# Cross-attention and mixture-of-experts layer: fewer constant loads, a second load queue, and the value products in another place

## The diff under test

- Seven constant arrays (eight DMAs) become three (three DMAs): the identity with Wh, the two 256x256 weights, and the mask with the router weight, gamma and beta. The waits follow the new arrays.
- The two halves of x are issued from ScalarE's queue, ahead of its first wait; the context, in two halves, and the constants stay on SyncE's.
- The zeros of the slot table are issued right behind the constants; the two shared-expert weights come behind them.
- TensorE computes value product 0 behind the scores, value product 1 behind the gates and the first transposes of z, and 2 and 3 behind the second attend. ScalarE's copies follow that order, and value products 0 and 3 have other PSUM banks.

```diff
@@ -46,12 +46,12 @@
 ZROWS = 8
 STEPS = B + 5
 
-P_BANK, V_BANK, SCORE = (2, 3, 6, 7), (4, 5, 0, 2), (3, 6)
+P_BANK, V_BANK, SCORE = (2, 3, 6, 7), (2, 5, 0, 7), (3, 6)
 X_BANK, W_BANK = (0, 1, 0, 1), (0, 3, 0, 3)
 HALF = 4 * S
 
 
-def program(nc, x, ctxT, Wh, wg, wo, gam, bet, gw, wa, wb, wsg, wsd, cst, out):
+def program(nc, x, ctxT, idw, wgo, cst, wa, wb, wsg, wsd, out):
     f32, i32, u32 = mybir.dt.float32, mybir.dt.int32, mybir.dt.uint32
     ALU, ACT, AX = mybir.AluOpType, mybir.ActivationFunctionType, mybir.AxisListType
 
@@ -83,17 +83,17 @@
         WR = XN[:, :, :].rearrange("p b d -> p (b d)").rearrange("p (k n) -> p k n", k=KD)
         SH = XNT[:, :, :].rearrange("p k n -> p (k n)").rearrange("p (b d) -> p b d", b=B)
         YN = PT[:, :, :].rearrange("p h n -> p (h n)").rearrange("p (b d) -> p b d", b=B)
-        WH3 = sb("WH3", [128, 3 * H * HD])
+        IDW = sb("IDW", [128, 128 + 3 * H * HD])
+        IDN, WH3 = IDW[:, 0:128], IDW[:, 128:128 + 3 * H * HD]
         WH, WHT, WW = (WH3[:, j * H * HD:(j + 1) * H * HD].rearrange("p (h e) -> p h e", h=H) for j in range(3))
-        WGT = sb("WGT", [128, KD, D])
-        WOT = sb("WOT", [128, KD, D])
-        GWT = sb("GWT", [128, KD, E])
+        WGO = sb("WGO", [128, 2 * KD * D])
+        WGT, WOT = (WGO[:, j * KD * D:(j + 1) * KD * D].rearrange("p (k n) -> p k n", k=KD) for j in range(2))
         WSG = sb("WSG", [128, KD, 2 * SF])
         WSD = sb("WSD", [FC, SF // FC, D])
-        GAM = sb("GAM", [128, KD])
-        BET = sb("BET", [128, KD])
-        CST = sb("CST", [128, 512])
-        IDN, TRI, MASK = CST[:, 0:128], CST[:, 128:256], CST[:, 256:512]
+        CST = sb("CST", [128, 384 + KD * E + 2 * KD])
+        TRI, MASK = CST[:, 0:128], CST[:, 128:384]
+        GWT = CST[:, 384:384 + KD * E].rearrange("p (k n) -> p k n", k=KD)
+        GAM, BET = (CST[:, 384 + KD * E + j * KD:384 + KD * E + (j + 1) * KD] for j in range(2))
         ONE = sb("ONE", [128, 128])
         IOE = sb("IOE", [128, BLK * E])
         THR = sb("THR", [128, COLS])
@@ -168,7 +168,7 @@
         PS = ctx.enter_context(nc.psum_tensor("PS", [128, 8, 512], f32))
 
 
-        ld = {n: sem("ld_" + n) for n in ("ctx0", "ctx1", "wh", "x0", "x1", "idn", "cst", "wg", "wo", "gb", "gw", "wsg", "wsd")}
+        ld = {n: sem("ld_" + n) for n in ("ctx0", "ctx1", "idw", "x0", "x1", "cst", "wgo", "wsg", "wsd")}
         s_const, s_init = sem("s_const"), sem("s_init")
         s_wt, s_wtc, s_ww, s_wwc, s_p, s_pc, s_v, s_vc, s_xn, s_xt, s_xta, s_xtd = (
             sem(n) for n in ("s_wt", "s_wtc", "s_ww", "s_wwc", "s_p", "s_pc", "s_v", "s_vc", "s_xn", "s_xt", "s_xta", "s_xtd"))
@@ -236,31 +236,20 @@
 
         @block.sync
         def _(sp):
-            def x_in(half):
-                sp.dma_start(X[:, 4 * half:4 * half + 4, :], x[:, 4 * half:4 * half + 4, :]).then_inc(ld[f"x{half}"], 16)
-
             def ctx_in(half):
                 cols = slice(half * HALF, (half + 1) * HALF)
                 sp.dma_start(CT[:, :, cols], ctxT[:, :, cols]).then_inc(ld[f"ctx{half}"], 16)
 
-            sp.dma_start(WH, Wh).then_inc(ld["wh"], 16)
-            sp.dma_start(IDN, cst[:, 0:128]).then_inc(ld["idn"], 16)
+            sp.dma_start(IDW[:, 0:128 + H * HD], idw).then_inc(ld["idw"], 16)
             ctx_in(0)
-            x_in(0)
-            x_in(1)
             ctx_in(1)
-            sp.dma_start(CST[:, 128:512], cst[:, 128:512]).then_inc(ld["cst"], 16)
-            sp.dma_start(WGT[:], wg).then_inc(ld["wg"], 16)
-            sp.dma_start(WOT[:], wo).then_inc(ld["wo"], 16)
-            sp.dma_start(GAM[:], gam).then_inc(ld["gb"], 16)
-            sp.dma_start(BET[:], bet).then_inc(ld["gb"], 16)
-            sp.dma_start(GWT[:], gw).then_inc(ld["gw"], 16)
-            sp.dma_start(WSG[:], wsg).then_inc(ld["wsg"], 16)
-            sp.dma_start(WSD[:], wsd).then_inc(ld["wsd"], 16)
-
+            sp.dma_start(CST[:], cst).then_inc(ld["cst"], 16)
+            sp.dma_start(WGO[:], wgo).then_inc(ld["wgo"], 16)
             sp.wait_ge(s_xinit, 1)
             sp.dma_start(xs[0:128 * E, :].rearrange("(p k r) c -> p k (r c)", p=128, r=ZROWS),
                          ZROW.unsqueeze(1).to_broadcast([128, E // ZROWS, ZROWS * ROW])).then_inc(s_xinit, 16)
+            sp.dma_start(WSG[:], wsg).then_inc(ld["wsg"], 16)
+            sp.dma_start(WSD[:], wsd).then_inc(ld["wsd"], 16)
             sp.wait_ge(s_const, 1)
             for j in range(2):
                 sp.dma_start(acc[j][N:N + 128, :], ZERO[:, 0:D]).then_inc(s_init, 16)
@@ -471,28 +460,28 @@
                                                 bias=BET[:, k:k + 1], scale=GAM[:, k:k + 1])
                 last.then_inc(s_zg, 1)
 
+            for half in range(2):
+                act.dma_start(X[:, 4 * half:4 * half + 4, :], x[:, 4 * half:4 * half + 4, :]).then_inc(ld[f"x{half}"], 16)
             act.wait_ge(s_wt, 1)
             nc.scalar.copy(WHT, PS[:, 0, 0:256].rearrange("p (h e) -> p h e", h=H)).then_inc(s_wtc, 1)
             act.wait_ge(s_ww, 1)
             nc.scalar.copy(WW, PS[:, 1, 0:256].rearrange("p (h e) -> p h e", h=H)).then_inc(s_wwc, 1)
-            for j in range(2):
-                product(j)
-            value(0)
-            value(1)
-            for j in range(2, 4):
+            for j in range(4):
                 product(j)
             for g in range(2):
                 act.wait_ge(s_xt, g + 1)
                 nc.scalar.copy(XNT[:, :, g * 256:(g + 1) * 256],
                                PS[:, X_BANK[g], :].rearrange("p (k n) -> p k n", k=KD)).then_inc(s_xta, 1)
-            value(2)
-            value(3)
+            value(0)
             relu_gate(0)
             normalise(0)
             relu_gate(1)
-            act.wait_ge(ld["gb"], 32)
+            act.wait_ge(ld["cst"], 16)
             affine(0)
+            value(1)
             normalise(1)
+            value(2)
+            value(3)
             for i in range(STEPS):
                 if 0 <= i - 1 < B:
                     r = i - 1
@@ -941,8 +930,7 @@
 
             pe.wait_ge(s_init, 2)
             warm(512)
-            pe.wait_ge(ld["wh"], 16)
-            pe.wait_ge(ld["idn"], 16)
+            pe.wait_ge(ld["idw"], 16)
             for h in range(H):
                 last = tr(PS[:, 0, h * 128:(h + 1) * 128], WH[:, h, :], IDN)
             last.then_inc(s_wt, 1)
@@ -969,19 +955,20 @@
             scores(0)
             pe.wait_ge(s_xtd, 2)
             scores(1).then_inc(s_sc, 1)
-            value(2)
-            value(3)
+            value(0)
             pe.wait_ge(s_a, 1)
-            pe.wait_ge(s_vc, 2)
+            pe.wait_ge(s_vc, 1)
             attend(0)
-            pe.wait_ge(ld["wg"], 16)
-            pe.wait_ge(s_vc, 3)
+            pe.wait_ge(ld["wgo"], 16)
             gate(0)
             gate(1)
             z_rows(0)
+            value(1)
+            pe.wait_ge(s_vc, 2)
             attend(1)
-            pe.wait_ge(s_vc, 4)
-            pe.wait_ge(ld["wo"], 16)
+            pe.wait_ge(s_wrc, 1)
+            value(2)
+            value(3)
             for i in range(STEPS):
                 if 0 <= i - 2 < B:
                     k = i - 2
@@ -1021,8 +1008,6 @@
                     last.then_inc(s_wo, 1)
                 if 0 <= i - 1 < B:
                     r = i - 1
-                    if r == 0:
-                        pe.wait_ge(ld["gw"], 16)
                     pe.wait_ge(s_htc, r + 1)
                     for k in range(KD):
                         last = mm(PS[:, LOGIT, 0:E], HT[:, k, r * S:(r + 1) * S], GWT[:, k, :],
@@ -1031,6 +1016,7 @@
                 if i + 1 < B:
                     z_rows(i + 1)
                 if i == 0:
+                    pe.wait_ge(s_vc, 4)
                     attend(2)
                     attend(3)
                 if 1 <= i < 3:
...
```

More of the change, by code:

```diff
@@ L1128, in shape_constants @@
     tri = np.triu(np.ones((128, 128), f), 1)
-    return np.ascontiguousarray(np.concatenate([np.eye(128, dtype=f), tri, mask_t], axis=1), dtype=f)
+    return np.eye(128, dtype=f), np.concatenate([tri, mask_t], axis=1)
 def kernel(**inputs):
@@ L1138 @@
     gu = a["L0_ffn_w_gate_up"].reshape(E, SF, KD, 128).transpose(0, 3, 2, 1)
+    flat = lambda w: chunk(w, 128).reshape(128, -1)
+    eye, tri_mask = shape_constants()
     arrays = {
@@ L1141 @@
         "ctxT": a["ctx_2048"].reshape(N, H, HD).transpose(2, 1, 0),
-        "Wh": a["L0_xattn_Wh"].transpose(1, 0, 2),
-        "wg": chunk(a["L0_xattn_wg_w"], 128),
-        "wo": chunk(a["L0_xattn_wo_w"], 128),
-        "gam": a["L0_xattn_gn_gamma"].reshape(KD, 128).T,
-        "bet": a["L0_xattn_gn_beta"].reshape(KD, 128).T,
-        "gw": chunk(a["L0_ffn_gate_w"].T, 128),
+        "idw": np.concatenate([eye, a["L0_xattn_Wh"].transpose(1, 0, 2).reshape(128, H * HD)], axis=1),
+        "wgo": np.concatenate([flat(a["L0_xattn_wg_w"]), flat(a["L0_xattn_wo_w"])], axis=1),
+        "cst": np.concatenate([tri_mask, flat(a["L0_ffn_gate_w"].T), a["L0_xattn_gn_gamma"].reshape(KD, 128).T,
```

(2 more changed lines are left out.)

## The program it belongs to

```
x = x + xattn(layernorm(x), ctx, ctx)
x = x + ffn(layernorm(x))

xattn: Q, K, V = (x, k, v heads) @ Wh            # 2 heads of 128
       A = max(|sum_b (Q K^T / sqrt(128) * D)|, 1)  # decay mask D, summed over the batch
       O = A V;  Y = groupnorm(O) * gamma + beta
       return relu(x @ wg) * Y @ wo
ffn:   softmax(x @ gate_w), top 6 of 64 experts, normalised;  silu(g) * u, down, weighted sum
       + shared expert of width 352
...
```

## Where the time went without the edit

| | before |
|---|---|
| median of 3 runs | 308.62 us |
| profiled execution | 309.38 us |
| its span | 307.5 us |
| TensorE busy | 263.3 us (86%) |
| GpSimd busy | 182.8 us (59%) |
| GpSimd's scatters of token rows (L390), 48 | 47.5 us, 989 ns each, 17.5 us idle before them |
| share of the chain: GpSimd scatters / the DMA of zeros | 15% / 10% |
| one ScalarE copy of 512 columns out of PSUM | 0.59 us |

### Profiler output for the unedited kernel

One profiled execution on the slowest core, in us unless ns is written; L12 is line 12 of the kernel. 1 busy time (PEld: TensorE's weight loads), 2 busy tenths in 40 slices (PEclk: granted clock), 3 DMA queues, 4 the chain that ended last, 5 costly groups with the idle time before them and its releaser, 6 DMA issues.

```text
span 307.5 us, 6850 instructions
## 1 busy us (share of the span) xinstructions
PE 263.3 (86%) x1704; PEld 229.5 (75%) x1704; DVE 143.4 (47%) x638; ACT 128.6 (42%) x376; POOL 182.8 (59%) x160
## 2 busy tenths in 40 slices
PE   7898767888899779999999999999999999997000
PEld 4495545666677469999999999999999999997000
DVE  3844887777786113453333333333334443344036
ACT  2515334233233225555555455555555555554000
POOL 8202178787777404666666666666667888888200
PEclk9999989999999979999999999999999999999555
DMA  6999999999633547999999999999999999566975
GB/s 167 379 420 430 414 362 390 386 386 391 240 122 126 142 130 201 335 327 338 337 351 333 342 335 340 348 321 333 340 340 342 342 331 207 71 76 95 285 238 194
DMA packets 47196, 89.08 MB, mean 290 GB/s; under 512 B 6508, under 2 KB 32189, under 8 KB 45877
## 3 DMA queue, kind: packets, MB, share of 16 engines
q1 hardware_dynamic: 24405, 60.51, 53.0%
q0 software_dynamic: 12816, 17.12, 27.9%
q10 hardware_dynamic: 9936, 11.01, 10.5%
HBM read 58.08 MB, written 30.54 MB: 288 GB/s over the span
## 4 chain that ended last, share of the span: by engine, by line
PE 51%; POOL 16%; issue 11%; DMA 11%; DVE 3%; DVEq 3%; SPq 2%; ACTq 1%; ACT 0%
PE PS L1076 29%; POOL x_slots L390 15%; DMA x_slots<-WA 10%; PE PS L1088 9%; PE PS L1089 9%; PE PS L1065 5%; DVE X L871 1%; POOL RS L384 1%; ACTq L538 1%; DVEq L828 1%; DMA x_slots<-HX,SLOT 1%; DVEq L821 1%; DVE XN L871 1%; SPq L244 0%; SPq L240 0%
## 5 line engine op out<-in xcount | busy, mean ns | idle before, releaser
L1076 PEld LDWEIGHTS PS<-XT,WA 128*128 128x128 f32 (+1 forms) x852 | 106.9, 189 | 4.0 <-issue 0.5
L1076 PE MATMUL PS<-XT,WA 128*128 128x128 f32 (+1 forms) x852 | 107.4, 276 | 0.3 <-ACT XT L543 0.3
L414 POOL DMA_INDIRECT acc<-PT,IDR x52 | 81.2, 1561 | 34.0 <-ACT PT L573 23.3
L816 DVE TENSOR_TENSOR AC<-SG,PS 128x128 f32<-128x128 f32 x71 | 20.5, 288 | 95.7 <-ACT SG L550 82.5
L390 POOL DMA_INDIRECT x_slots<-HX,SLOT x48 | 47.5, 989 | 17.5 <-issue 13.6
L573 ACT ACTIVATE PT<-PS,WT 128x256 f32<-128x256 f32 x70 | 33.2, 474 | 35.5 <-PE PS L1089 34.5
L414 POOL DMA_INDIRECT out_rows<-PT,IDR x18 | 28.2, 1568 | 25.7 <-ACT PT L573 22.9
L1088 PE MATMUL PS<-WA,AC 128*128 128x256 f32 x140 | 41.8, 380 | 0.0
L1089 PE MATMUL PS<-WB,AC 128*128 128x256 f32 x140 | 41.6, 379 | 0.0
L543 ACT COPY XT<-PS 128x256 f32<-128x256 f32 x73 | 27.1, 372 | 22.8 <-PE PS L1065 22.8
L549 ACT ACTIVATE SG<-PS 128x128 f32<-128x128 f32 x71 | 19.7, 278 | 29.2 <-PE PS L1076 29.2
(11 more groups left out here) (140 smaller groups left out, 297.7 us busy)
## 6 DMA issues: line engine op xcount, KB each, us to landing
WA<-in_wa SPq DMA_DIRECT2D x71, 496.0 KB
x_slots<-WA SPq DMA_DIRECT2D x1, 8704.0 KB, 30.0
VXG<-x_slots ACTq DMA_DIRECT2D x64, 136.0 KB, 6.1
WB<-in_wb SPq DMA_DIRECT2D x71, 48.0 KB
acc<-ZERO SPq DMA_DIRECT2D x2, 1152.0 KB, 19.6
CT<-in_ctxT SPq DMA_DIRECT2D x2, 512.0 KB, 6.2
X<-in_x SPq DMA_DIRECT2D x2, 512.0 KB, 6.4
out_rows<-X SPq DMA_DIRECT2D x8, 128.0 KB
```

Source lines behind the costliest of these rows:

```text
L414: pool.indirect_dma_start(acc[u % NACC], bass.IndirectOffsetOnAxis(ap=IDR[:, u:u + 1], axis=0), YS[:, u % YR, :], None, compute_op=ALU.add ...
L816: v.tensor_tensor(AC[:, w % 2, 0, :], SG[:, w % 2, 0, :], PS[:, 4 + w % 2, 0:128], ALU.mult)
L1076: last = mm(PS[0:n, (4 if c == 2 else 2) + w % 2, c % 2 * 128:(c % 2 + 1) * 128], WA[:, base:base + n], XT[:, w % 2, k, :], start=(k == 0) ...
```

## On the chip

Slower: a run takes 1.0% more time than it did.

| | before | after |
|---|---|---|
| median of 10 runs | 309.52 us | 312.5 us |
| profiled execution | 309.38 us | 310.8 us |
| its span | 307.5 us | 308.7 us |
| first half of x landed, VectorE starts on it | 8.47 us | 5.93 us |
| first half of the context landed, TensorE starts on it | 6.52 us | 8.58 us |

The changed kernel takes 1.0103 times the time of before, 95% interval 1.0056 to 1.0149: about 1% slower, clear of the noise. (The 10 runs of before include the 3 whose median was 308.62 us.)

The account below looks back on a forecast made before the run. It took GpSimd's run of 48 scatters, released by zeros and slots, as the bound: 3 us won by early x, 3.0 given back, first scatter 0.5 us sooner with the zeros no longer binding, hence 307.9 us, range 305.8 to 310.2.

Parts of the forecast that it names:

- 0.5 us of gain at the first scatter: Start of GpSimd's scatters: first scatter at 38.9 instead of 39.40 us, about half a microsecond behind slots staying near 38.4.
- x lands some 3 us sooner, and the scores follow: Ahead of the scores: x on its own queue flows beside the context, ending VectorE's 4.82 us wait some 3 us sooner.
- The 3.0 us given back behind the scores: Between affine step and first output product: a copy, second attend and last two value products, 3.57 us instead of 0.60.
- The tie between zeros and slots: Before the first scatter: zeros landed at 38.72, slots ready at 38.43, only 0.3 us sooner, so both paths must shorten.
- 5 and 35 to 36: Zeros of the slot table: issued fifth at about 5 us instead of 8.72, estimated to land at 35 to 36.
- The one way to slower that was named: Early loads: x and context share engines, x gains only 1 us, slots come at 40.4, time 310.2 us.
- the forecast's 1.27: GpSimd at the front's end: 48 scatters of token rows, one every 1.27 us, each waiting only for the one before.

## Looking back

### Why the prediction was wrong

**The main cause of the outcome is that the changed loads, meant to win 3 us, won nothing: they hold back the context, and TensorE, which idles for it, then computes at half pace.** The scores start 0.81 us later instead of 3 us sooner, so nothing pays for the 2.71 us that the moved value products cost behind them, and the first scatter starts at 42.92 us instead of 39.40. The loads do this by themselves: with the loads changed and the value products left in place, the first scatter starts at 42.92 us too.

The forecast was 307.9 us against the 308.62 known then, from 0.5 us of gain at the first scatter; the kernel took 1.0103 times as long as before (1.0056 to 1.0149). The step that failed is "x lands some 3 us sooner, and the scores follow". x did land 2.5 us sooner (8.47 to 5.93). The scores started 0.81 us later (15.71 to 16.52). They need the context products too, and these became the later of the two: the first half of the context was used at 8.58 us instead of 6.52, and the four products then took 5.73 us.

**Even with the context where it was, the scores could not have followed x by 3 us.** Of the kernel before:

```profile
6.52 1.16 PE L910 MATMUL PS<-WH,CT 128*128 128x128 f32 x8 [0.92 <-DMA CT<-in_ctxT]
...
11.08 1.98 PE L904 MATMUL PS<-CT,WH 128*128 128x512 f32 x4 [0.79 <-DMA CT<-in_ctxT]
...
14.57 1.30 PE L896 MATMUL PS<-CST,XN 128*128 128x128 f32 x8 [0.15 <-DVE XN L645]
...
15.71 3.74 PE L917 MATMUL PS<-XNT,PT 128*128 128x128 f32 x32
```

The transposes ahead of the scores waited for x by way of its normalisation (DVE XN), but the last context products had ended only at 13.06 (11.08 + 1.98). Where the products are the bound, the scores start 2.21 us behind their end, in the changed kernel (14.31 to 16.52) and with products of zeros in TensorE's idle time (12.49 to 14.70). By that, an estimate, an earlier x alone could have moved the scores from 15.71 to 15.3, 0.4 us and not 3. The second bound right behind the first was left out of the sum.

**Why the context was late.** x on ScalarE's queue shares the DMA engines with SyncE's queue. With x put back on SyncE's queue between the context halves, and all else of the change kept, the context was used at 6.52 again and the identity with Wh at 3.16 instead of 5.00. The Trainium skill, page "DMA: Bandwidth & Descriptors", section "Issuing engines are not separate DMA queues", says that DMAs issued by different engines end on the same 16 DMA engines and interleave; this trace agrees, by the 2.06 us that the context lost while x gained 2.5. The same section says that only issue time is saved by it; here 247 GB/s were moved in the first 8 us with two queues and 182 with x put back, and these runs do not tell whether the earlier issue of x accounts for all of that.

**Why the products were slow.** They ran at 0.85 us a pass over 512 columns until about 12.2 us, half the pace of the 0.43 later. Before, a value product stood at 6.52 and TensorE was seldom idle; after, it had nothing to do from 3.4 to 5.0, where it waited for the identity with Wh, and from 7.4 to 8.6, where it waited for a copy and then for the context. With products of zeros put into these gaps the same four products took 3.66 us and the first scatter started at 41.10, 1.82 us sooner: about half of the 3.52 us is this. With x put back on SyncE's queue the granted clock is recorded as 0.51 from 12 to 14 us, which is the 1.2 GHz level, behind 2.65 us without work. The Trainium skill, page "TensorE: Matmul & The Clock Gate", section "Part 1: The HAM clock gate", says that the engine runs at half rate by default and that activity lifts it; the runs agree, by the 3.66 us with the gaps filled and the 5.73 without.

**The 3.0 us given back behind the scores was right in kind and nearly in size.** The forecast had the copy of the second value product, the second attend and the last two value products stand before the first output product, 2.97 us more than before. From the end of the affine step to that product it then took 3.29 us (27.78 to 31.07), where the forecast had 3.57 and before it was 0.60. With the value products alone moved, the stretch from scores to slots grew by 2.70 us, and with the full change by 2.71. What was not seen is what the move frees ahead of the scores. With the loads changed and the value products in their old place, the scores start at 19.24 and not 16.52: two value products stand in what has become the critical stretch. They cost 2.72 us there and 2.71 in the new place.

**So the two parts do not add.** At the first scatter the loads alone bring 3.52 us, the value products alone 2.36 (41.76), and both together 3.52. On top of the new loads the move is neutral; on top of the old loads it costs, because x was the bound and the place ahead of the scores was free. The whole times do not rank the two parts: 311.44 us with the loads alone (ratio 1.0068, 1.0030 to 1.0107) and 313.63 with the value products alone (1.0122, 1.0086 to 1.0157), with overlapping intervals and the other order. The order by first scatter rests on one trace of each.

**The tie between zeros and slots was read wrongly.** The forecast had the first scatter bound by the zeros of the slot table, with the slots ready almost as late, and its whole gain of 0.5 us was that the scatter would follow the slots by half a microsecond once the zeros came sooner. The profile did name the zeros, landed at 38.72, as what released the first scatter at 39.40. But the scatter starts 0.97 us behind the slots in all eight kernels, at 38.43 + 0.97 in the kernel before. With the zeros issued ahead of the shared-expert weights, and nothing else changed, they landed 3.6 us sooner, and the time was 1.0006 times that of before (0.9968 to 1.0043). So of the gain that was forecast, no part existed. In the changed kernel the zeros are the sixth DMA on SyncE's queue and not the fifth; they were issued at 4.11 us and landed at 33.5, where 5 and 35 to 36 were forecast, and it made no difference.

**The one way to slower that was named had the right place but the wrong mechanism.** It had x gain only 1 us for sharing the engines with the context. x gained 2.5; the loss fell on what it shared them with.

**The sum.** 0.81 at the scores and 2.71 behind them are the 3.52 us at the first scatter, and the scatters keep that distance: from the start of the first to the start of the last it is 64.46 us before and 64.47 after. (That is 1.37 us for each on the mean; the forecast's 1.27 leaves out the places where GpSimd computes something else between two scatters.) The medians differ by 3.0, the spans of the two profiled executions by only 1.2. Most of what is missing there lies in the expert stage: its first gate product starts 3.43 us later in the kernel after (110.62 to 114.05), its last down product only 1.79 (282.27 to 284.06), and from 110 to 115 us the granted clock is 0.66 in the one of before and 1.00 in the one of after. That the change causes this is not shown. Why the median with the value products alone is 4.3 us above before, when its first scatter is 2.36 later, is open too.

Open: how the delay divides exactly between the late context and the half pace is known within bounds alone. With the loads changed, the value products in their old place and products of zeros in the gaps, the first scatter starts at 40.79: 2.1 us are the half pace and at most 1.4 the late context, because the products of zeros delayed the others a little themselves. Not tried: x on ScalarE's queue but issued only when the first half of the context has landed.

### What to carry to other kernels

- Before a load is made earlier, write down every input of the step that it feeds with its landing time and the work between, and ask which comes last once this one is gone. A second queue can hold back what lies in the first; put first what the longest chain of compute needs.
- Work that looks free ahead of a bound may be what keeps TensorE at full clock, and a place that is free today is critical once another load comes later. Count the pace of the matmuls, not only their number.
- Where two waits end within a microsecond of each other, take the distance from each to the released instruction over several runs. The one with a constant distance is the bound, whatever the profile names.

### What the runs showed of the hardware

- The granted clock in the records can read full where TensorE runs at half pace: in the kernel after it reads 1.00 from 8.5 to 12.8 us, while each pass over 512 columns takes 0.85 us until about 12.2 and later 0.43. Where the record did fall, to 0.51 from 12 to 14 us with x back on SyncE's queue, the rows are slow as well (sixteen transposes in 3.19 us from 13.90, 2.60 before). In these kernels the pace of the rows was the better witness early on. Of the kernel after (us; busy time of PE, PEld, DVE, ACT and POOL, granted clock, DMA share, GB/s):

```profile
10.50:12.50 2.00, 2.00 (x4) 0.96 (x3) 1.93 (x7) 0.68 (x2) 0.70 (x1) 1.00 1.02 428
```

- With x on a second queue the loads moved more in the first 8 us: 240 to 247 GB/s in the four kernels with x on ScalarE's queue, 177 to 188 in the four with it on SyncE's, where it is also issued later (2.35 us before, 0.72 after). Of the kernel after and of the one with x put back on SyncE's queue:

```profile
0.00:8.00 8.00, 4.41 (x10) 2.25 (x10) 4.38 (x13) 2.03 (x3) 6.91 (x19) 1.00 0.76 247
```

```profile
0.00:8.00 8.00, 5.58 (x14) 2.93 (x14) 2.38 (x3) 2.34 (x4) 6.91 (x19) 1.00 0.69 182
```

- Nearly the same idle time had different results: 2.65 us without matmuls was followed, about 1 us after work began again, by a granted clock of 0.51 with x back on SyncE's queue; 2.56 us was followed by full pace with the value products alone moved (two context products in 1.98 us from 10.75).
- GpSimd's first scatter starts 0.97 us after the end of the VectorE instruction that writes its slots, in eight of eight kernels, one trace of each.
